# A gated delta-rule layer and a soft mixture: block load in two transfers, chunk lists reordered, two waits of the weight splits

**Profiler page.** How to read it: one execution, slowest core, us unless ns; L and a number is a source line. 1 busy time by engine, 2 the same in 40 slices (tenths; PEclk the granted TensorE clock), 3 DMA queues, 4 the chain that set the end, 5 groups by cost and what they waited for, 6 DMA issues and landing times.

```text
span 1254.0 us, 26991 instructions
## 1 busy us (share of the span) xinstructions
PE 1138.2 (91%) x8600; PEld 862.8 (69%) x8600; DVE 949.4 (76%) x2195; ACT 737.6 (59%) x1385; POOL 299.9 (24%) x373
## 2 busy tenths in 40 slices
PE   3588989898888977999999999999999999999998
PEld 2377767676677766568678568678468688477687
DVE  4568878788788884899757798656898666998655
ACT  3445555555555542578755478755477854487754
POOL 3345544555555541100002000002000012000012
PEclk9689999999999997999999999999999999999999
DMA  5112332223223313331327121337030346000045
GB/s 181 36 36 71 92 93 69 68 68 76 69 69 90 88 53 89 102 91 32 84 53 165 37 43 27 84 67 160 27 68 5 80 88 144 22 1 1 18 103 132
DMA packets 176941, 90.33 MB, mean 72 GB/s; under 512 B 117152, under 2 KB 170400, under 8 KB 176864
## 3 DMA queue, kind: packets, MB, share of 16 engines
q1 hardware_dynamic: 169808, 71.74, 24.5%
q0 software_dynamic: 5792, 17.05, 4.9%
q10 hardware_dynamic: 1264, 0.53, 0.2%
HBM read 38.42 MB, written 25.69 MB: 51 GB/s over the span
## 4 chain that ended last, share of the span: by engine, by line
PE 42%; DVE 23%; issue 10%; DMA 9%; ACT 6%; SPq 5%; DVEq 0%; POOL 0%; ACTq 0%; POOLq 0%
PE m_wide L1952 14%; DMA Mrep<-M_dram 8%; PE m_wide L1835 7%; PE m_wide L1929 5%; SPq L285 5%; PE m_wide L1915 4%; DVE m_Dm L1534 3%; DVE tmp L569 2%; PE m_wide L1940 2%; DVE Zc L580 2%; DVE m_El L1542 2%; DVE cmax L1505 2%; DVE rmax L1511 2%; ACT m_Eh L1717 2%; PE m_wide L1889 2%
## 5 line engine op out<-in xcount | busy, mean ns | idle before, releaser
L1472 POOL DMA_DIRECT2D out_dram<-m_o x64 | 35.5, 555 | 639.6 <-DVE m_o L1656 636.5
L1889 PE MATMUL m_wide<-m_X,m_Eh 128*128 128x257 f16 (+1 forms) x1024 | 171.1, 273 | 2.3 <-DVE m_El L1542 2.2
L1952 PE MATMUL m_wide<-m_Ph,m_Th 128*128 128x257 f16 x512 | 141.7, 277 | 10.5 <-DVE m_Pl L1581 10.5
L1835 PE MATMUL m_wide<-seT,XT 128*128 128x512 f16 x672 | 147.3, 379 | 0.1
L1952 PE MATMUL m_wide<-m_Ph,m_Tl 128*128 128x257 f16 x512 | 140.7, 275 | 0.0
L1952 PE MATMUL m_wide<-m_Pl,m_Th 128*128 128x257 f16 x512 | 140.4, 274 | 0.0
L1889 PE MATMUL m_wide<-m_X,m_El 128*128 128x257 f16 (+1 forms) x512 | 139.7, 273 | 0.0
L1835 PEld LDWEIGHTS m_wide<-seT,XT 128*128 (+1 forms) x672 | 65.5, 98 | 77.6 <-ACT L L1690 1.1
L1889 PEld LDWEIGHTS m_wide<-m_X,m_Eh 128*128 128x128 f16 x1024 | 99.2, 98 | 19.6 <-issue 3.5
L1690 ACT COPY L<-m_wide 128x512 f32<-128x512 f32 (+1 forms) x112 | 65.2, 585 | 77.0 <-PE m_wide L1835 76.2
L1753 ACT COPY m_Tl<-m_wide 128x1024 f16<-128x1024 f16 x64 | 64.7, 1011 | 75.5 <-PE m_wide L1940 75.5
(11 more groups left out here) (197 smaller groups left out, 2723.2 us busy)
## 6 DMA issues: line engine op xcount, KB each, us to landing
L<-in_L_attn_x_dram SPq DMA_DIRECT2D x16, 512.0 KB, 7.3
Mrep<-M_dram SPq DMA_DIRECT2D x16, 512.0 KB
x_dram<-x SPq DMA_DIRECT2D x16, 512.0 KB, 7.2
m_X<-X_dram SPq DMA_DIRECT2D x128, 64.0 KB, 1.8
m_x1t<-x_dram POOLq DMA_DIRECT2D x32, 256.0 KB, 3.5
out_dram<-m_o POOLq DMA_DIRECT2D x64, 128.0 KB, 2.5
X_dram<-Xh SPq DMA_DIRECT2D x16, 256.0 KB, 2.3
X_dram<-Xl SPq DMA_DIRECT2D x16, 256.0 KB, 2.3
```

Source lines behind the costliest of these rows:

```text
L1835: last = pe.matmul(lg[t % 4], XT[:, sx * KD + k, bass.ds((4 * g + t) * P, P)], seT[:, ss, k, z * HS:(z + 1) * HS], start=(c == 0), stop=(c ...
L1889: last = pe.matmul(acc[v][q], e[t % 4][:, qs], X[:, sx, bass.ds(4 * g + t, 1), 0:XW].rearrange("q a n -> q (a n)"), start=first and e is E ...
L1952: last = pe.matmul(co[p], a, pp[:, e, 0:XW], start=(c == 0), stop=(c == 3 * NS - 1))
```

**Old kernel.**

| what | value |
|---|---|
| median of three runs | 1261.44 us |
| time of the profiled execution | 1255.7 us |
| its span | 1254.0 us |
| PE, DVE, ACT, POOL busy, share of the span | 91%, 76%, 59%, 24% |
| granted TensorE clock, mean | 0.973 of full speed |
| stretch 240 to 350 us (chunk loop): PE, DVE, ACT, POOL busy | 96.88, 88.12, 61.65, 57.86 of 110 us |
| DVE waiting for the DMA of Mrep, 130 to 450 us | 13.6 us in 11 waits |
| DVE waiting for TensorE ahead of M (L559), 130 to 450 us | 12.3 us in 11 waits |
| chain that ended last: the DMA of Mrep | 8% of the span |

**Task.**

```python
# layer 1, on layernorm(x), x of 4 x 2048 x 256, state S of 128 x 128 per batch
q, v = x @ Wq + bq, x @ Wv + bv
k = normalised(x @ Wk + bk)
alpha, beta, gate = sigmoid(x @ Wa + ba), sigmoid(x @ Wb + bb), sigmoid(x @ Wg + bg)
def step(S, ins):
    trans = a_t * (I - b_t * k k^T)
    S = S @ trans + b_t * v k^T
    o = (q @ S) * g_t
y = o @ Wo + bo                        # x = x + y
# layer 2, on layernorm(x): a soft mixture over 1024 slots, HID = 1024
logits = rms(x) @ rms(slots)^T         # 4 x 2048 x 1024
dispatch = softmax(logits, over the tokens)
h = gelu((dispatch^T @ xn) @ w1); processed = h @ w2
out = softmax(logits, over the slots) @ processed      # x = x + out
```

**Modification.** The load of Mrep becomes two transfers of 256 KB, rows 0 to 7 and rows 8 to 15 of each block, each with a semaphore; VectorE waits for the second at product step 8. The lists of the chunk loop are ordered otherwise on GpSimd, VectorE, ScalarE and TensorE; some items move to the list of the next step. In the mixture the initial count of `tp_ps` is 2 in place of 1: ScalarE's wait is raised by one and stays the same wait, while VectorE's in `split_weights` stays as written and so asks for one transpose of its parity less. ScalarE's exponentials of the first weights stand one place later among the copies of `processed`. `going` and `turning` become one semaphore.

```diff
-                sp.dma_start(Mrep[:, :, :, :].rearrange("p s b t -> p (s b t)"),
-                             M_dram.rearrange("e (a s) b t -> e a (s b t)", a=1).broadcast_to([NBK, BS, BS * B * BS]))\
-                    .then_inc(Mrep_in, 16)
+                for rows_in, s in ((Mrep_in, 0), (Mrep_late, HROWS)):
+                    sp.dma_start(Mrep[:, s:s + HROWS, :, :].rearrange("p s b t -> p (s b t)"),
+                                 M_dram[:, s:s + HROWS].rearrange("e (a s) b t -> e a (s b t)", a=1)
+                                 .broadcast_to([NBK, BS, HROWS * B * BS])).then_inc(rows_in, 16)
...
 GpSimd, step:
-                    cut(i + 2, q, 0)
-                if live(i + 2):
                     decayed_keys(i + 2, q)
-                if live(i + 2):
-                    residual(i + 2, q)
+                if live(i + 1):
+                    decayed_queries(i + 1, r)
...
                     cut(i + 3, r, 1)
-                if live(i + 2):
-                    decayed_queries(i + 2, q)
+                if live(i + 3):
+                    cut(i + 3, r, 0)
+                if live(i + 3):
+                    residual(i + 3, r)
...
 VectorE, product and step:
+                    if s == HROWS:
+                        dve.wait_ge(Mrep_late, 16 * (c + 1))
...
+                if live(i + 3):
+                    turned_low(i + 3, 0)
...
+                if live(i):
+                    variance(i)
+                if live(i + 3):
+                    biases(i + 3, r, 0)
                 for s in range(BS - 1):
...
+                    if s == 6: biases(i + 3, r, 3)
+                    column(i + 2, s)
+                    if s == 0: doubling(i + 1, r, 2)
+                    if s == 7: biases(i + 3, r, 1)
                     if s == 10: weights(i + 1, r)
-                    if s == 10: next_state(i + 1, r, 0) and (i + 1, r, 1)
...
                 gated, statistics_in(2, 3), decays(i + 3, r, 0)
+                    next_state(i + 1, r, 0)
+                    next_state(i + 1, r, 1)
                 decays(i + 3, r, 1), moments_in, system(i + 3, r), next_state(2, 3)
-                low_part(i)
                 decays_from_start(i + 3, r, 0)
+                residual(i + 1, r)
                 doubling(i + 2, q, 0)
+                statistics(i + 1, 0)
                 decays_from_start(i + 3, r, 1)
-                residual(i + 1, r)
-                statistics(i + 1, 0)
+                turned_low(i + 4, 1)
                 statistics(i + 1, 1)
-                turned_low(i + 4, 1)
-                moments(i + 1)
+                low_part(i)
                 doubling(i + 2, q, 1)
                 right_side(i + 2, q)
-                turned_low(i + 4, 0)
-                variance(i + 1)
+                moments(i + 1)
                 biases(i + 4, q, 2)
-                biases(i + 4, q, 0)
-                doubling(i + 2, q, 2)
...
 ScalarE, step (turned_Z 2, products 2 and turned_state move to the head of the next step):
+                    turned_Z(i + 1, 2)
+                    products(i + 1, 2)
+                    turned_state(i + 1)
+                    decayed(i + 2, q)
                     updates(i + 1)
...
 TensorE, step (the last doubling and the updates move to the head of the next step):
+                    products(i + 1, r, 2)
+                    keys_values(i + 3, 0)
+                    doubling(i + 1, r, 2)
+                    keys_values(i + 3, 3)
+                    updates(i + 1, r)
+                    keys_values(i + 3, 1)
                     turn_updates(i + 1)
...
                     turn_Z(i + 2, q, 1)
+                    recall(i + 2, q)
+                    products(i + 2, q, 1)
                     turn_x(i + 4, 0)
-                    products(i + 2, q, 1)
-                    turn_state(i + 2)
                     doubling(i + 2, q, 1)
-                    recall(i + 2, q)
-                    turn_Z(i + 2, q, 2)
                     keys_values(i + 4, 2)
+                    turn_Z(i + 2, q, 2)
+                    turn_state(i + 2)
...
 the mixture:
-                    act.wait_ge(tp_ps[p], n + 1)
+                    act.wait_ge(tp_ps[p], n + 2)
...
-                for t in range(2):
-                    weights(0, t)
+                weights(0, 0)
                 for q in range(QS):
                     processed_high(0, q)
-                    if q < 2:
-                        weights(0, q + 2)
-                    elif q == 2:
+                    if q < QS - 1:
+                        weights(0, q + 1)
+                    if q == 2:
                         act.activation(table[:, 1:2], zero[:, :], ACT.Gelu)
...
-                pe.sem_inc(tp_ps[p], 1)
+                pe.sem_inc(tp_ps[p], 2)
```

More of the change, by code:

```diff
@@ L156, in attention @@
         moff = [room_of_L(1, NCUT * B * P).rearrange("p (n b d) -> p n b d", n=NCUT, b=B) for q in range(2)]
+        HROWS = BS // 2
         Mrep = sb("Mrep", [P, BS, B, BS])
@@ L225, in attention @@
             "M_out Mrep_in tmp_ok col_ok base_ok Z0_ok ZT_ps ZT_ok P1T_ps P1T_ok Z_ps Z_ok").split())
+        Mrep_late = sem("Mrep_late")
         (kr_ps, rt_ps, X0_ok, S_ok, U_ps, U_ok, UT_ps, UT_ok, R_ps, R_ok, sc_ps, PT_ok, OT_ps, OT_ok, y_ps, x1_ok,
@@ L717, in step @@
                 at = i if isinstance(i, int) else None
+                if live(i + 3):
+                    turned_low(i + 3, 0)
+                if at == NCH - 4:
+                    slots_scaled()
+                if live(i):
+                    variance(i)
+                if live(i + 3):
+                    biases(i + 3, r, 0)
                 for s in range(BS - 1):
@@ L720, in step @@
                         product(i + 2, s)
[L721 to L724, removed]
+                    if s == 6:
+                        if live(i + 3):
+                            biases(i + 3, r, 3)
+                    if live(i + 2):
+                        column(i + 2, s)
+                    if s == 0:
+                        if live(i + 1):
+                            doubling(i + 1, r, 2)
+                    if s == 7:
+                        if live(i + 3):
+                            biases(i + 3, r, 1)
                     if s == 10:
@@ L728, in step @@
                     if s == 10:
[L729 to L739, removed]
+                        if live(i + 4):
+                            statistics_in(i + 4, q, 0)
+                            statistics_in(i + 4, q, 1)
                 if live(i + 2):
@@ L743, in step @@
                     gated(i + 1, r)
-                if live(i + 3):
-                    decays(i + 3, r, 0)
                 if live(i + 4):
@@ L748, in step @@
                     statistics_in(i + 4, q, 3)
+                if live(i + 3):
+                    decays(i + 3, r, 0)
+                if live(i + 1) and live(i + 2):
+                    next_state(i + 1, r, 0)
+                    next_state(i + 1, r, 1)
                 if live(i + 3):
@@ L769, in step @@
                     next_state(i + 1, r, 3)
+                if live(i + 3):
+                    decays_from_start(i + 3, r, 0)
+                if live(i + 1):
+                    residual(i + 1, r)
+                if live(i + 2):
+                    doubling(i + 2, q, 0)
+                if live(i + 1):
+                    statistics(i + 1, 0)
+                if live(i + 3):
+                    decays_from_start(i + 3, r, 1)
+                if at == NCH - 3:
+                    slots_low()
+                if live(i + 4):
+                    turned_low(i + 4, 1)
+                if live(i + 1):
+                    statistics(i + 1, 1)
                 if at == NCH - 1:
@@ L774, in step @@
                     low_part(i)
[L775 to L783, removed]
-                    residual(i + 1, r)
-                if live(i + 1):
-                    statistics(i + 1, 0)
-                if live(i + 1):
-                    statistics(i + 1, 1)
-                if live(i + 4):
-                    turned_low(i + 4, 1)
-                if live(i + 1):
-                    moments(i + 1)
                 if live(i + 2):
@@ L798, in step @@
                     mixture_weights(5)
-                if live(i + 4):
-                    turned_low(i + 4, 0)
-                if at == NCH - 4:
-                    slots_scaled()
                 if live(i + 1):
-                    variance(i + 1)
+                    moments(i + 1)
                 if live(i + 4):
                     biases(i + 4, q, 2)
-                if live(i + 4):
-                    biases(i + 4, q, 0)
-                if live(i + 2):
-                    doubling(i + 2, q, 2)
             def early_maxima(t):
@@ L958, in step @@
                 at = i if isinstance(i, int) else None
[L959 to L963, removed]
+                if live(i + 1):
+                    turned_Z(i + 1, 2)
+                if live(i + 1):
+                    products(i + 1, 2)
```

(24 more changed lines are left out.)

**Outcome.** Change in run time: -1.4%.

The changed kernel took 1237.9 us (median of four runs, 1233.96 to 1246.28), beside 1259.47 us for the kernel before (median of four). The medians are 21.6 us apart. The ratio, which is taken from the fast runs alone with a 95% interval of its own and so is not the quotient of the medians, is 0.986 (0.9814 to 0.9907), so about 18 us less. The profiled execution has a span of 1237.2 us in place of 1254.0 us, 16.8 us less.

A forecast was written before the change was run, and what follows sets the result against it. The prediction took the ring through M's stores and the Mrep load to bound the loop, with VectorE nearly as tight. From 1261.4 us, 20 us (loop) and 9 us (mixture), less a little for head and tail, gave 1234 us, 1214 to 1254.

The forecast's parts named there:

- 20 us from the loop: Chunk loop: each step was put 1.3 us shorter, times 15 steps, 20 us in all.
- 9 us from the mixture: Mixture: 8 us from the looser wait and 1 to 2 us from the exponentials' place, counted as 9 us.
- TensorE's combination waited for the last Pl: Mixture: TensorE waits 10.5 us in four batches before the first combination; the looser wait should give 8 us.
- The later place of ScalarE's exponentials: Mixture: moving the exponentials should give 1 to 2 us of a 3.3 us wait.
- The loop's ring: Chunk loop: M, eight stores, Mrep load of about 7.7 us, VectorE's columns, heads, keys, M again close a 28.1 us step.
- Net the first product can start 1 to 1.5 us sooner: Chunk loop: what the halved load's earlier first half leaves after the later load start, 1 to 1.5 us per step.
- The halved load: Chunk loop: halving the load of Mrep should bring its first half about 3.5 us sooner.
- the later Xl: Chunk loop: Xl comes later on VectorE and SyncE stores it first, so the load starts some 2 us later.
- The two state updates taken out of the columns give 0.6 us to the way to M: Chunk loop, VectorE: two state updates leave the columns, which shortens the way to M by 0.6 us.
- The other side: Chunk loop: late Xl and recall waiting for GpSimd stretch each step 1.5 us, ending at 1275 us; slower by over 0.5%: 0.06.

**Why the prediction was right in its number and wrong in its make-up.**

The main cause of the measured gain is in the mixture, not in the chunk loop. With the mixture's two edits alone the kernel took 0.9905 of the time before, about 12 us less; with the loop's changes alone (new order and halved load) it took 0.9976, with an interval that includes 1. The prediction had 20 us from the loop and 9 us from the mixture; the trace shows 3.8 us up to the last stretch of the first batch's dispatch and 13.0 us behind it. So the loop's term was some 16 us too large and the mixture's 4 us too small, and the second makes good only a quarter of the first. The forecast saving was 27 us (1261.4 to 1234 us), and the measured one is 21.6 us by the medians and about 18 us by the ratio. That 1234 us came within 4 us of 1237.9 us is thus in good part luck, and the range of 20 us to either side was wide enough to hold an error of this size.

**The mixture, right in mechanism and too small.** The prediction said that TensorE's combination waited for the last Pl (the low half of "processed", the product that it multiplies), because VectorE held it behind a split of weights that waited for a transpose it did not need. That is what the runs show: with that wait alone loosened, TensorE's wait ahead of the combination fell from 10.5 to 4.2 us, and the stretch from the last of the first batch's dispatch to the end of the kernel from 662.9 to 653.3 us. These 9.6 us are more than the 6.3 us of waiting, and the clock is most of the rest. The first tile of the combination took 4.14 us in the first batch and 4.28 us in the last before, and 2.82 us in all four with the looser wait, which is 2.8 us in sum. The first batch's tile before and after (start us, us, what):

```profile
644.74 4.14 PE m_wide L1952 x24
```

```profile
638.37 2.82 PE m_wide L1956 x24
```

The stretch from 645 to 650 us before, with its length, the busy us of PE, PEld, DVE, ACT and POOL, the granted clock, the DMA share and GB/s:

```profile
645.00:650.00 5.00, 5.00 (x37) 4.02 (x35) 0.82 (x3) 0.81 (x2) 0.00 (x0) 0.66 0.00 0
```

In the kernel before the granted clock was 0.66 from 645 to 650 us, a mean of a time at each of TensorE's two levels, 2.4 and 1.2 GHz, right behind 2.66 us without a matmul; in the changed kernel the idle time is 1.08 us and the clock stays at 1.00 from 638 to 643 us. The two batches between took 2.82 us before as well, at a clock of 1.00 and behind 2.66 us of idle time: a gap of 2.54 to 2.66 us was followed by a lower clock in two cases of four, and the one of about 1.1 us in none of four. This is the direction that the Trainium skill gives in TensorE: Matmul & The Clock Gate, Part 1: the clock is released by activity and has only these two levels. The later place of ScalarE's exponentials gave 3.8 us more where 1 to 2 us were forecast: the whole wait for the first Pl (3.3 us) went, and not half of it.

**The loop's ring, where the prediction failed.** In each step VectorE computes M, SyncE stores it and loads its blocks back, and VectorE's columns begin with a first product on them. SyncE stores Xl, the low half of a chunk's output, ahead of that load, and the new order has Xl later on VectorE. The step that failed is "Net the first product can start 1 to 1.5 us sooner". Both of its terms were seen, and both were mis-sized. The halved load was put at 3.5 us and gave 2.59 us; the later Xl was put at 2 us and cost 2.74 us. Their sum is a first product 14.65 us behind M in place of 14.50 us, and a step of 27.97 us in place of 27.98 us. What proves the cost of Xl is one move in SyncE's list: with the block load issued ahead of the store of Xl, and nothing else changed, a step went from 27.97 to 25.46 us and the kernel from 1237.9 to 1210.4 us. What proves the worth of the halved load is the old order with the halved load alone: 26.59 us a step, ratio 0.9821, 18 us faster than the new order and the halved load together without the mixture's edits. And the whole change with the load in one transfer took 32.17 us a step, ratio 1.0257. So the new order is good only once SyncE does not make the load wait: it then reaches a step that the old one does not (25.46 against 26.59 us), and as the change has it, it gives back what the halving brings.

**What the loop gained at its ends.** The first steps have no Xl to store yet. There the changed kernel issued the load 7.02 us behind M (M at 86.24 us) and the step took 25.38 us, beside 27.82 us for the step that starts at 88.63 us before. By the fourth M, the changed kernel is 4.8 us ahead (111.62 against 116.45 us). It does not keep that: its last step takes 29.68 us where the one before takes 26.35 us, and the M behind it is only 1.7 us ahead (448.94 against 450.62 us). Two traces with the old loop and other edits in the mixture have their fourth M at 115.18 and 113.51 us, so a part of these few microseconds is the spread between executions.

**"The two state updates taken out of the columns give 0.6 us to the way to M", half right.** The columns take 9.12 us before and 8.6 us in the steps at full clock after, but the way from the columns to M grew from 4.07 to about 4.2 us, and the mean of the two together over all eleven steps is only 0.16 us better. Four of the eleven steps of the changed kernel lasted 28.9 to 29.3 us, with columns of about 9.45 us and 4.7 us to M. The granted clock is 0.94 over each of these four (as from 112 to 141 us), and is 1.00 over each of the other seven (as from 170 to 197 us). Before, two of eleven steps have 0.94; their columns are as short as in the others, and the way to M takes 5.65 in place of 4.07 us. That the lower clock makes these steps long is read from their coincidence and was not tried.

**The other side.** The prediction's strongest way to a slower kernel was a late Xl, and on TensorE the product "recall" placed where it waits for GpSimd, that together stretch each step by 1.5 us. The first half was real, 2.74 us, and the halved load just cancelled it; TensorE's waits from 130 to 450 us have no row for recall, and that half did not come.

**What to carry to other kernels.**

Time each part of a change alone: here the halved load by itself (ratio 0.9821) did as much as the whole change (0.986), and the new order took back what it brought. In a list that one engine issues in order, the place of a store counts as much as its size: look for what stands ahead of the transfer that closes the ring, and when its data are ready under the new order. When an order is changed on one engine, read the issue list of the others again; here one item of SyncE's list was worth 27 us and hid a 2.6 us shorter transfer in every step. And an idle gap of TensorE costs more than its length where the clock falls behind it: here 1.3 to 1.5 us more in two of four batches.

**What the runs showed of the hardware.**

A VectorE instruction can look busy while it is held by GpSimd. Xl took 2.10 us in the kernel before, and 1.33 us in the changed one, with the same operands. GpSimd's timeline around Xl in the changed kernel:

```profile
289.06 1.27 POOL L427 TENSOR_TENSOR kTg_<-kT,gbc_ 128x512 f32<-128x512 f32 x1
290.29 2.27 POOL L434 TENSOR_TENSOR qTg_<-qT_,gbc_ 128x512 f32<-128x512 f32 x1
```

Xl starts at 290.08 and ends 1.08 us after the first of these, which ends at 290.33. Before, it starts at 313.15 us and ends 1.09 us after the GpSimd product that runs from 312.87 to 314.16. The same 1.07 to 1.09 us stand between the two ends in each of the twelve steps from 110 to 430 us of either trace. So its own work is read as about 1.1 us, and the rest of its time as waiting for the instruction that GpSimd had begun. The next GpSimd instruction, started about when the first one ends, takes 2.27 us where one of the same shape takes 1.27 us, as if it waited in turn for Xl. The Trainium skill says this in SBUF — State Buffer, "SBUF: two separate sides": a VectorE instruction with two inputs in SBUF and a GpSimd instruction that reads SBUF share a pair of ports under an exclusive lock, which the one that started first keeps to its end. The trace agrees, in the 1.08 us above. Sixteen times 0.77 us is 12 us of the 15.7 us by which VectorE's busy time fell, and the chunk loop's step was none the shorter for it.

The block load of 512 KB, spread from DRAM over the partitions, took 7.34 us from its issue to the first product (mean of eleven steps before), and its first half 4.75 us in the changed kernel. The second 256 KB thus cost 2.59 us, some 100 KB a microsecond. If the first 256 KB cost as much, about 2.2 us are left as a fixed part (4.75 less 2.59); that is an estimate. No trace has this load alone: the store of Xl (256 KB) is issued 0.6 to 1.1 us ahead of it, and the store of x (512 KB) 0.9 to 1.5 us behind it, so the rate is one of this mix. The Trainium skill has a formula in DMA: Bandwidth & Descriptors, "Anatomy of one DMA — SWDGE (gpsimd) path", for transfers issued by GpSimd: about 2.0 us fixed and 436 KB a microsecond. The estimated fixed part of these loads of SyncE is near it. The rate is not: an estimate by the formula gives 0.6 us for the halving, and the traces have 2.6 us. Whether the other transfers or the shape of the load make the difference is open.
